# Context scores as three rounded passes, with keys split by GpSimd

**Profile.** One profiled execution on the slowest core, in us unless ns is written; L12 is line 12 of the kernel. 1 busy time (PEld: TensorE's weight loads), 2 busy tenths in 40 slices (PEclk: granted clock), 3 DMA queues, 4 the chain that ended last, 5 costly groups with the idle time before them and its releaser, 6 DMA issues.

```text
span 978.1 us, 13155 instructions
## 1 busy us (share of the span) xinstructions
PE 803.9 (82%) x4114; PEld 560.1 (57%) x4114; DVE 701.0 (72%) x1885; ACT 449.2 (46%) x896; POOL 316.5 (32%) x343
## 2 busy tenths in 40 slices
PE   4999999799979996869995878999966517999990
PEld 2654674277427643747773455667654516888870
DVE  5689877987797678564554745667687977777776
ACT  2377356535643574333332335353622305676760
POOL 2000010020002002275553583333341455676740
PEclk9899999999999999788997889999997657999995
DMA  7000000000000000427994710000000412564718
GB/s 257 22 1 22 22 1 22 22 22 1 22 1 1 10 13 0 172 120 219 297 251 108 246 54 12 1 21 2 22 1 0 167 49 60 185 225 161 250 59 268
DMA packets 47795, 82.89 MB, mean 85 GB/s; under 512 B 5648, under 2 KB 36368, under 8 KB 47472
## 3 DMA queue, kind: packets, MB, share of 16 engines
q1 hardware_dynamic: 39664, 60.15, 18.0%
q0 software_dynamic: 7632, 20.85, 7.4%
q10 hardware_dynamic: 432, 1.05, 0.3%
HBM read 60.14 MB, written 21.89 MB: 84 GB/s over the span
## 4 chain that ended last, share of the span: by engine, by line
PE 45%; DVE 31%; ACT 9%; issue 5%; POOL 4%; DMA 4%; DVEq 0%; SPq 0%; ACTq 0%; POOLq 0%
DVE psums L1750 6%; PE ring_psum L569 4%; PE ring_psum L554 4%; PE acc_psum L613 3%; PE ring_psum L601 3%; PE ring_psum L784 2%; PE ring_psum L846 2%; PE ring_psum L865 2%; PE ring_psum L796 2%; PE acc_psum L784 2%; ACT probs L1328 2%; PE ring_psum L984 2%; PE ring_psum L1006 2%; PE ring_psum L640 2%; DMA xg<-l_rows,source 1%
## 5 line engine op out<-in xcount | busy, mean ns | idle before, releaser
L1750 DVE TENSOR_TENSOR psums<-psums,probs 128x1024 f32<-128x1024 f32 x88 | 107.7, 1224 | 23.6 <-ACT probs L1328 15.0
L1328 ACT ACTIVATE probs<-ring_psum,mbias,rkey 128x512 f32<-128x512 f32 x128 | 89.2, 781 | 26.3 <-PE ring_psum L601 19.5
L613 PE MATMUL acc_psum<-probs,vals 128*64 128x512 f32 x384 | 93.8, 610 | 0.0
L1160 POOL TENSOR_SCALAR rowhot<-iota,rrow 128x128 f16<-128x128 f32 x24 | 14.0, 604 | 190.8 <-DVE rtile L1828 130.4
L1256 POOL DMA_INDIRECT y_choices<-y,y_to x40 | 42.8, 1070 | 46.2 <-DVE y L2293 37.0
L1184 POOL DMA_INDIRECT xg<-h_rows,source x47 | 44.5, 947 | 37.1 <-PE ring_psum L776 33.2
L601 PE MATMUL ring_psum<-qhi,khi 64*128 64x512 f32 x192 | 44.7, 455 | 12.7 <-ACT probs L1328 5.1
L1328 ACT ACTIVATE probs<-ring_psum,lbias,rkey 128x512 f32<-128x512 f32 x64 | 44.8, 780 | 17.3 <-PE ring_psum L601 14.4
L1243 POOL DMA_INDIRECT xg<-l_rows,source x40 | 47.5, 1187 | 14.9 <-issue 9.1
L984 PE MATMUL ring_psum<-eT_parts,w_parts 128*128 128x320 f32 x288 | 48.5, 323 | 3.6 <-issue 2.3
L846 PE MATMUL ring_psum<-ctx_t,uT 128*128 128x512 f32 x100 | 48.5, 623 | 2.8 <-ACT uT L1418 1.6
(11 more groups left out here) (396 smaller groups left out, 2053.4 us busy)
## 6 DMA issues: line engine op xcount, KB each, us to landing
w<-in_w SPq DMA_DIRECT2D x32, 512.0 KB, 7.3
y_rows<-ysb SPq DMA_DIRECT2D x47, 128.0 KB, 3.9
ctx_in<-in_ctx SPq DMA_DIRECT2D x8, 512.0 KB, 3.9
e_gu<-in_e_gu SPq DMA_DIRECT2D x1, 4096.0 KB, 13.8
ctx_t<-in_ctxT SPq DMA_DIRECT2D x8, 512.0 KB, 5.4
ctx_n<-in_ctx SPq DMA_DIRECT2D x8, 512.0 KB, 5.7
y_choices<-zeros SPq DMA_DIRECT2D x1, 4096.0 KB, 15.7
y_both<-y_choices SPq DMA_DIRECT2D x16, 256.0 KB, 5.9
```

Of the source, the lines that this page charges most:

```text
L613: last = pe.matmul(acc_psum[h * DH0:(h + 1) * DH0, m % 2, :], vals[:, j, (2 * p + h) * DH0:(2 * p + h + 1) * DH0], probs[:, n % NPROB, h, ...
L1328: act.activation(probs[:, n % NPROB, h, :], ring.bank(key), ACT.Exp, bias=lbias[:, :] if j < TB else mbias[:, b, j - TB:j - TB + 1], scale ...
L1750: dve.tensor_tensor(dst, dst, src, ALU.add).then_inc(psums_added, 1)
```

**Old kernel.**

| what | value |
|---|---|
| time, median of 3 (range) | 974.25 us (973.56 to 977.5) |
| profiled execution, its own time | 979.82 us |
| span of the profiled execution | 978.1 us |
| PE busy | 803.9 us (82%) |
| DVE busy | 701.0 us (72%) |
| ACT busy | 449.2 us (46%) |
| POOL busy | 316.5 us (32%) |
| HBM read, written | 60.14 MB, 21.89 MB |
| mean granted TensorE clock | 0.913 |

**Task.**

```python
x = x + _L1_xattn_ref(_layernorm(x, axis=-1), ctx_1024, ctx_1024)
# per batch: q 512 x 256, k = v = context 1024 x 256
w = jnp.einsum('nqe,nke->nqk', qs, ks)
w = jax.nn.softmax(w * scale, axis=-1)      # scale = 1/4
a = jnp.einsum('nqk,nke->nqe', w, vs)
```

**Change tried.** The scores of the second context attention become three passes of float32r matmuls: high query x high key, high query x low key, low query x high key. ScalarE writes the high part of the turned queries, VectorE subtracts for the low part. The keys are split once, on GpSimd, during the first attention: 16 pieces of 128 x 512 are loaded, copied to the rounded type, subtracted, and both parts stored to memory. The high parts are loaded into `ctx_t` where the keys were loaded before; the low parts, 1 MB, are loaded per query tile into two buffers. The zeros of `y_choices` are stored in the first attention instead of after the routed experts. The turn of the next chunk's queries moves ahead of other work in the orders of TensorE and ScalarE. Some small tiles move to a shared region of memory.

```diff
             def context_scores(n):
                 c, s = divmod(n, B)
-                for k in range(KC):
-                    if c and s == 0:
-                        ring.wait_evacuated(pe, ("uT", c, k))
-                    if c == 0:
-                        ring.wait_evacuated(pe, ("uT", 0, min(s, 2), k))
+                if c == 0:
+                    pe.wait_ge(uT_high, KC * (min(s, len(FIRST_GROUPS) - 1) + 1))
+                elif s == 0:
+                    pe.wait_ge(uT_high, KC * turned_of(c))
                 for half in range(2):
                     bank = ring.take(pe, ("cs", n, half))
+                    keys = slice(half * 512, (half + 1) * 512)
                     for k in range(KC):
-                        last = pe.matmul(bank, uT[:, k, s * P:(s + 1) * P], ctx_t[:, k, s, half * 512:(half + 1) * 512],
-                                         start=(k == 0), stop=(k == KC - 1))
+                        pe.matmul(bank, uT[:, k, s * P:(s + 1) * P], ctx_t[:, k, s, keys], start=(k == 0), stop=False)
+                    if half == 0:
+                        pe.wait_ge(ctx_lo_loaded[n % 2], 16 * (n // 2 + 1))
+                    for k in range(KC):
+                        pe.matmul(bank, uT[:, k, s * P:(s + 1) * P], ctx_lo[:, n % 2, k, keys], start=False, stop=False)
+                    for k in range(KC):
+                        if half == 0 and c == 0:
+                            ring.wait_evacuated(pe, ("uT", 0, min(s, len(FIRST_GROUPS) - 1), k))
+                        elif half == 0 and s == 0:
+                            ring.wait_evacuated(pe, ("uT", c, k))
+                        last = pe.matmul(bank, uT_lo[:, k, s * P:(s + 1) * P], ctx_t[:, k, s, keys], start=False, stop=(k == KC - 1))
                     last.then_inc(unit_done, 1)
...
                 context_scores(i)
+                if phase == 3 and c + 1 < TB:
+                    turn_context(c + 1)
                 if phase == 2 and c >= 2:
                     project_out(c - 2)
...
                 if i >= 1:
                     context_turn(i - 1)
-                if phase == 3 and c + 1 < TB:
-                    turn_context(c + 1)
...
+                else:
+                    load_piece(0)
+                    load_piece(1)
+                    sp.wait_ge(zeros_made, 1)
+                    sp.dma_start(y_choices[0:2 * NT * P, :].rearrange("(t p) d -> p t d", p=P), bc(zeros[:, :], 1, 2 * NT)).then_inc(zeros_stored, 16)
+                for q in range(NPIECE * b, NPIECE * (b + 1)):
+                    store_piece(q)
+                    if q + 2 < NPIECE * B:
+                        load_piece(q + 2)
             store_normalized(B - 1)
...
-                    sp.dma_start(ctx_t[:, k, b, :], a["ctxT"][:, k, b, :]).then_inc(ctx_t_loaded, 16)
+                    sp.dma_start(ctx_t[:, k, b, :].bitcast(F32), ctx_hi_rows[:, k, b, :]).then_inc(ctx_t_loaded, 16)
...
-            sp.wait_ge(zeros_made, 1)
-            sp.dma_start(y_choices[0:2 * NT * P, :].rearrange("(t p) d -> p t d", p=P), bc(zeros[:, :], 1, 2 * NT)).then_inc(zeros_stored, 16)
...
+            def load_low(n):
+                if n >= 2:
+                    ring.wait_done(sp, ("cs", n - 2, 1))
+                else:
+                    ring.wait_evacuated(sp, ("source", 0))
+                sp.dma_start(ctx_lo[:, n % 2, :, :].bitcast(F32), ctx_lo_rows[n % B]).then_inc(ctx_lo_loaded[n % 2], 16)
...
+            def split_piece(q):
+                pool.wait_ge(piece_loaded[q % 2], 16 * (q // 2 + 1))
+                if q >= 2:
+                    pool.wait_ge(piece_stored[q % 2], 32 * (q // 2))
+                link(pool.tensor_copy(piece_hi[:, q % 2, :], piece[:, q % 2, :]))
+                pool.tensor_tensor(piece_lo[:, q % 2, :], piece[:, q % 2, :], piece_hi[:, q % 2, :].bitcast(F32),
+                                   ALU.subtract).then_inc(piece_split, 1)
...
             for b in range(B):
                 scale_queries(b)
                 if b + 1 < B:
                     add_bias(b + 1)
+                for q in range(NPIECE * b, NPIECE * (b + 1)):
+                    split_piece(q)
                 if b:
                     row_onehots(b - 1)
...
# ScalarE
+                if phase == 3 and c + 1 < TB:
+                    ring.wait_done(act, ("cs", i, 1))
+                    for k in range(KC):
+                        ring.wait_done(act, ("uT", c + 1, k))
+                        act.activation(uT[:, k, :], ring.bank(("uT", c + 1, k)), ACT.Copy).then_inc(uT_high, 1)
...
-                if phase == 3 and c + 1 < TB:
-                    for k in range(KC):
-                        ring.wait_done(act, ("cs", i, 1))
-                        copies(("uT", c + 1, k), uT[:, k, :])
...
# VectorE
+            def turned_low(c, g=0):
+                tiles = FIRST_GROUPS[g] if c == 0 else range(B)
+                cols_of = slice(tiles[0] * P, (tiles[-1] + 1) * P)
+                for k in range(KC):
+                    key = ("uT", 0, g, k) if c == 0 else ("uT", c, k)
+                    dve.wait_ge(uT_high, KC * (g if c == 0 else turned_of(c) - 1) + k + 1)
+                    dve.tensor_tensor(uT_lo[:, k, cols_of], ring.bank(key)[:, cols_of], uT[:, k, cols_of].bitcast(F32),
+                                      ALU.subtract).then_inc(ring.evacuated(key), 1)
...
                 context_max(i)
+                if phase == 3 and c + 1 < TB:
+                    turned_low(c + 1)
```

More of the change, by code:

```diff
@@ L42 @@
 NPROB = 4
+PIECE = 512
+NPIECE = SC // PIECE * KC
 NYG = 4
@@ L163, in build @@
         wtmp = sb("wtmp", [P, TB, 2])
-        ptmp = sb("ptmp", [P, NT, E])
         rank = sb("rank", [P, NT, 2])
@@ L169, in build @@
         rtile = sb("rtile", [P, NT, 2])
-        rowhot = sb("rowhot", [P, NT, 2, P], F16)
-        tilehot = sb("tilehot", [P, NT, 2, 48], F16)
         etiles = sb("etiles", [P, 3, E])
         signed16 = sb("signed16", [P, NT, 2], F16)
-        ecmp = sb("ecmp", [P, 48, E])
         eslot = sb("eslot", [P, 48])
@@ L192, in build @@
         at = [-(-base // 64) * 64]
-        hT_at = at[0]
+        routing_at = at[0]
+        rowhot = place(at, "rowhot", [P, NT, 2, P], F16)
+        tilehot = place(at, "tilehot", [P, NT, 2, 48], F16)
+        ecmp = place(at, "ecmp", [P, 48, E])
+        ptmp = place(at, "ptmp", [P, NT, E])
         hT = place(at, "hT", [P, KC, NT * P])
@@ L198, in build @@
         sh_dn = place(at, "sh_dn", [P, D])
+        shared_end = at[0]
         qkv_w = place(at, "qkv_w", [P, KC, QKV])
@@ L233, in build @@
         ctx_in = place(at, "ctx_in", [P, 2, TB, D])
+        zeros = place(at, "zeros", [P, D])
+        piece = place(at, "piece", [P, 2, PIECE])
+        piece_hi = place(at, "piece_hi", [P, 2, PIECE], F32R)
+        piece_lo = place(at, "piece_lo", [P, 2, PIECE], F32R)
         at = [phase_at]
@@ L238, in build @@
         ctx_n = place(at, "ctx_n", [P, B, CTB, D])
-        ctx_t = place(at, "ctx_t", [P, KC, B, SC])
+        ctx_t = place(at, "ctx_t", [P, KC, B, SC], F32R)
         work_at = at[0]
@@ L257, in build @@
         un = place(at, "un", [P, B, D])
-        uT = place(at, "uT", [P, KC, B * P])
+        uT = place(at, "uT", [P, KC, B * P], F32R)
         cprob = place(at, "cprob", [P, 2, SC])
@@ L277, in build @@
         eT_parts = place(at, "eT_parts", [P, 2, 2, KC, CAP1], F32R)
-        at = [hT_at]
+        at = [routing_at]
+        ctx_lo = place(at, "ctx_lo", [P, 2, KC, SC], F32R)
+        uT_lo = place(at, "uT_lo", [P, KC, B * P], F32R)
         att_s = place(at, "att_s", [P, B, H1, B])
@@ L286, in build @@
         rm = place(at, "rm", [P, 2, B])
-        zeros = place(at, "zeros", [P, D])
         dump_row = place(at, "dump_row", [P, NSLOT1])
@@ L290, in build @@
         y_to = place(at, "y_to", [P, E * RT1], U32)
+        assert at[0] <= shared_end
         at = [work_at]
@@ L310, in build @@
         y_rows = nc.dram_tensor("y_rows", (NSLOT0 * P, D), F32).ap()
+        ctx_hi_rows = nc.dram_tensor("ctx_hi_rows", (P, KC, B, SC), F32).ap()
+        ctx_lo_rows = nc.dram_tensor("ctx_lo_rows", (B, P, KC, SC), F32).ap()
         x_loaded = [sem(f"x_loaded{b}") for b in range(B)]
@@ L390, in build @@
         finished = sem("finished")
+        piece_loaded = [sem(f"piece_loaded{i}") for i in range(2)]
+        piece_split = sem("piece_split")
+        piece_stored = [sem(f"piece_stored{i}") for i in range(2)]
+        ctx_lo_loaded = [sem(f"ctx_lo_loaded{i}") for i in range(2)]
+        uT_high = sem("uT_high")
         banks = [ring_psum[:, i, :] for i in range(NRING)] + [acc_psum[:, i, :] for i in range(2)]
@@ L464, in combine, with turned_of, piece_of, wait_pieces @@
             eng.tensor_tensor(x[:, t, :], x[:, t, :], both[:, 1, :], ALU.add).then_inc(combined_later, 1)
+        def turned_of(c):
+            return len(FIRST_GROUPS) + c
+        def piece_of(q):
+            b, k, part = q // NPIECE, q % NPIECE // (NPIECE // KC), q % (NPIECE // KC)
```

(43 more changed lines are left out.)

**After the run.** The edit cost 2.3% of the run time.

The kernel became slower: 996.93 us, median of 4 runs (996.65 to 998.62), against 974.67 us (973.56 to 977.5); the ratio is 1.0231, with a 95% interval of 1.0208 to 1.0253. The prediction was 968 us, 960 to 981.

The account below looks back on a forecast made before the run. In the second context attention the chain of waits was taken to run through no single engine. About 6 us from cheaper scores and 1 us from the zeros, less about 1 us back, gave 968 us, 960 to 981.

Parts of the forecast that it names:

- GpSimd idles 60 us and more, so the splits find room: First attention: GpSimd idles 60 us and more between its pieces, so splits fit; TensorE and VectorE set the end there.
- The way named for a slower end: Splits slow VectorE's additions, low parts land late, some 0.6 us per tile and piece: 987 us; slower by over 0.5%: 0.21.
- Twelve matmuls for 2.75 us a tile: Second context attention's scores: twelve 512-column matmuls, 0.23 us apart, cost about 2.75 us instead of 3.43, 0.68 less per tile.
- 31/55 of the 11 us, about 6 us, should reach the end: Context scores: 31 of their 55 us are on the chain, so about 6 of 11 us saved over sixteen tiles count.
- The zeros "leave the stretch where the gathers are waited for", 1 us gained: The 4 MB of zeros leave the stretch where gathers of results are waited for: 1 us more gained.
- all 16 low loads hide: Second context attention: the 16 loads of 1 MB have two tile periods each and should hide.
- The turn put ahead, about 1 us back: Next query chunk's turn, ahead on TensorE, puts 0.9 us of work behind a wait; with VectorE's subtractions about 1 us lost.
- the eight of the prediction: Second context attention: VectorE gets eight subtractions, counted within the about 1 us given back.

**Why the prediction was wrong.**

The main cause of the 22.3 us is the work given to GpSimd. Its casts and subtractions of 128 x 512, 0.61 and 1.31 us each, hold up VectorE's small instructions in the first attention, where these instructions stand one behind the other in the chain of waits. Put into the kernel before by themselves, the splits took it from 975.7 to 987.3 us; cut from 512 columns to 8 in the changed kernel, with every load and store kept, they took it from 996.9 to 983.9 us, and the first attention was as long as before (333.5 us against 333.8; 345.4 with the full splits).

Point by point:

- **"GpSimd idles 60 us and more, so the splits find room": this is the step that failed.** GpSimd's queue had room (behind the splits it still waited 35 us for VectorE), but VectorE's instructions did not. Three batches carry splits ahead of a later batch and lost 5.0, 3.3 and 3.2 us, read from the distances between GpSimd's bias additions and query scalings. Steps of 0.19 us took up to 1.15 us and ended within 0.1 us of the GpSimd instruction beside them. The reciprocal root of 128 x 32 elements for the keys, which is made of them, took 6.25 us instead of 3.68 in each of the three: 7.7 of the 11.5 us. With the splits put into the kernel before it took 6.25 us as well, with splits of 8 columns 3.69. The trace of before had shown it: a 0.17 us step beside GpSimd's bias addition took 1.36 us and ended with it. The Trainium skill, "SBUF — State Buffer", section "Who interferes with whom", says that VectorE and GpSimd share a pair of memory ports and that where both want the pair the later one fully blocks; the joint ends here, 0.04 to 0.06 us apart, agree with that. The holding up goes both ways: behind VectorE's additions of probabilities GpSimd's subtraction took 2.13 us instead of 1.31, and with 8 columns 1.28 instead of 0.20.

- **The way named for a slower end was half right.** It had the splits slow VectorE and the low parts land late, for 987 us. The first half happened; but the instructions hit hardest were short ones in the key scaling, not the additions. The low parts hindered a gather; among TensorE's waits of the stage none is for a load of low keys.

- **Twelve matmuls for 2.75 us a tile: right.** They stand 0.23 us apart, 2.8 us a tile at full clock against 3.43.

- **"31/55 of the 11 us, about 6 us, should reach the end": wrong.** A share of the chain says who was last, not what a cut returns: the scores' part of the chain fell from 31 to about 24 us, and the context stage grew from 205.3 to 212.8 us. With only one of the three passes left (and splits of 8 columns), 29 us of TensorE work less, only 5.5 us came back, one fifth; up to 6.1 us were waited away there for VectorE's low parts of the queries, ahead of which that kernel could not start its pass. The chain from the query projection over VectorE's products and GpSimd's sums to the turn of the small attention's output keeps its length within about 1 us (29.0 and 30.4 us against 29.1 and 29.4 before, and 29.3 and 30.4 with one pass); TensorE comes to that turn sooner and waits 5.2 and 3.7 us instead of 3.0 and 1.5. Behind the second of these waits the granted clock stood at 0.50 for 5.4 us, 1.2 GHz instead of the 2.4 GHz of before, and the turn with one tile's scores took 6.45 us instead of 4.37: the cheaper tile cost more.

- **The zeros "leave the stretch where the gathers are waited for", 1 us gained: wrong.** Before, they were issued at 538.9 us, after the first gather had landed at 532.6. The eight gathers behind them landed in 5.2 to 7.0 us, and in the changed kernel the same eight in 2.7 to 4.7; but none of them stands in the chain of waits of before, and a gain was not seen. The first two low loads, issued at 536.5 us, took their place ahead of the gather: it landed in 5.85 us instead of 2.74, and the first scores started 2.8 us later. The prediction had all 16 low loads hide; the first two did not. With the two loads held until one tile of results was combined it landed in 2.76, and the kernel, with splits of 8 columns, took 982.0 instead of 983.9 us. With the two loads issued during the expert slots instead (full splits), the context stage became 5.6 us shorter and the stretch of the slots 5.7 us longer.

- **The turn put ahead, about 1 us back: not settled.** The stretch from the first turn to the next chunk's turn grew by 1.2 us, with some of VectorE's subtractions in it (twelve in all, not the eight of the prediction); TensorE's third pass waited 1.1 and 0.8 us for two of them. With the turn put back behind the probability turn, and ScalarE's copies and VectorE's subtractions with it, TensorE waited 4.3 us for one subtraction, and the kernel took 5.6 us more.

The distances add up to 11.5 us in the first attention and 7.5 us in the context stage, 19 of the 22.3 us. Of the 7.5 us, 2.8 lie ahead of the first scores; how the rest divides between the waits for VectorE's subtractions, the half clock and the order was not isolated. The other 3 were not located; the start alone, up to the second bias addition, differed by 3.6 us between executions.

**What to carry to other kernels.**

Idle time on GpSimd is not free time: before work is put there, look at what VectorE runs in the same microseconds, and search the trace for short VectorE instructions that already stretch to the end of a GpSimd instruction. A share of the chain of waits is not a price for work removed: follow the chain through the other engines, and ask where the faster engine will wait and at which clock it starts again. A large load placed just ahead of a small gather costs the gather; moving it elsewhere only helps if nothing waited for stands behind it there.

**What the runs showed that was not expected.**

- A VectorE step on 128 x 32 elements took 0.19 us alone and 1.15 us beside a GpSimd subtraction of 1.31 us; a GpSimd subtraction of 128 x 8 took 0.20 us alone and 1.28 us beside VectorE's 128 x 1024 additions. In both cases the instruction that waited was the shorter one.
- Two loads of 1 MB doubled the landing of a gather behind them, 2.74 to 5.85 us; issued some slots earlier, beside the stores of the experts' results, a 128 KB store took 11.35 us.
- Cutting 29 us of matmuls from the context stage lowered the mean granted clock between 540 and 740 us from 0.91 to 0.83.
